# A 128-row, filled convolution stage with two transfer queues, and operand stacks interleaved by row

## The diff under test

- `cw` and both `xa` tiles get 128 rows. Rows 64 to 127 of `cw` are zero, those of `xa` are one, and the convolution matmuls read all 128 rows, with the same result.
- Filling matmuls (128 rows, 512 columns, fp16, result unused) are put in: 5 ahead of the first convolution, 8 after block 0, 1 or 2 after each later one, 3 after the transposes of the first stage, 4 after k1. The warming matmuls go from 14 to 4.
- The normalising terms of block 0 are computed alone and first, with the short steps on VectorE; block 0's shifted x is made by VectorE instead of GpSimd. The wait for the parameters `cp` goes from TensorE.
- The loads of `w_in`, `ln_g` and `ln_b` move from ScalarE's queue to SyncE's. The last large square moves from ScalarE to GpSimd, ahead of two of its power instructions. Side work of VectorE in the blocks moves to one block later.
- Sample 0's eight stack transfers are issued four by SyncE and four by ScalarE.
- Every stack transfer writes rows r, r + 4, r + 8, ... instead of rows 32 r to 32 r + 31. q and k are permuted alike, so the scores are the same.

The diff, with little context; VectorE's moved side work is left out:

```diff
@@ -43,8 +43,8 @@
 CHUNKS = 8
-OPEN = 0
-FILL = (0,) * BLOCKS
+OPEN = 5
+FILL = (8, 1, 1, 1, 2, 1, 1, 1, 2)
 ENTRY = PAIRS * C
@@ -83,7 +83,7 @@
 AHEAD = 2
-WARM = 14
+WARM = 4
 QK = [n for n in USES if n in ("q0", "q1", "k0", "k1")]
@@ -150,7 +150,7 @@
-        cw = sb("cw", [BC, BLOCKS * TAPS, BC])
+        cw = sb("cw", [128, BLOCKS * TAPS, BC])
         cp = sb("cp", [128, 5, BLOCKS])
@@ -185,7 +185,7 @@
-        xa = [sb(f"xa{i}", [BC + 1, N]) for i in range(2)]
+        xa = [sb(f"xa{i}", [128, N]) for i in range(2)]
         xt = sb("xt", [BC, N])
@@ -236,7 +236,7 @@
         ones_set = sem("ones_set")
-        bn_ready = sem("bn_ready")
+        bn_ready, bn_power, cw_set, ld_cp = sem("bn_ready"), sem("bn_power"), sem("cw_set"), sem("ld_cp")
         conv_done = sem("conv_done")
@@ -321,6 +321,12 @@
+        def stack_rows(eng, dst, r, i):
+
+            part = 2 * i + (r % 2 if i else r // 2)
+            eng.dma_start(dst[r:128:4, i].rearrange("p h g n -> p h (g n)"),
+                          qk[:, part].rearrange("p g n -> p (g n)")).then_inc(stacked, 16)
+
         def one_b(a, b):
@@ -371,17 +377,21 @@
             sp.dma_start(xa[0][0:BC, :], x).then_inc(ld_x, 16)
-            sp.dma_start(cp[:], conv_p).then_inc(ld_conv, 16)
-            sp.dma_start(cw[:, TAPS:], conv_w[:, TAPS:]).then_inc(ld_conv_rest, 16)
+            sp.dma_start(cp[:], conv_p).then_inc(ld_cp, 16)
+            sp.dma_start(cw[0:BC, TAPS:], conv_w[:, TAPS:]).then_inc(ld_conv_rest, 16)
             sp.dma_start(bits8[:], c_bits).then_inc(ld_ex, 16)
             sp.dma_start(ow[:], out_w).then_inc(ld_ow, 16)
+            for r in range(2):
+                sp.dma_start(w32[C * r:C * r + C, :], w_in).then_inc(ld_win, 16)
+            for dst, src in ((lng, ln_g), (lnb, ln_b)):
+                sp.dma_start(dst[:], src).then_inc(ld_b, 16)
             sp.dma_start(fb[:, :, 0:C], fin_b).then_inc(ld_b, 16)
+            sp.dma_start(wf[:], w_fin).then_inc(ld_w, 16)
+            sp.dma_start(gb[:], gate_b).then_inc(ld_w, 16)
             for r in range(2):
                 sp.dma_start(pw32[C * r:C * r + C, :], proj_w).then_inc(ld_w, 16)
-            sp.dma_start(wf[:], w_fin).then_inc(ld_w, 16)
-            sp.dma_start(gb[:], gate_b).then_inc(ld_w, 16)
             for dst, src in ((ident, c_ident), (sums, c_sum), (power, c_power), (pb, proj_b)):
@@ -399,11 +409,8 @@
                         sp.wait_ge(work_dve, ring.freed(last))
-                        for r in range(4):
-
-                            part = 2 * i + (r % 2 if i else r // 2)
-                            sp.dma_start(stack[1 - par][D * r:D * r + D, i].rearrange("p h g n -> p h (g n)"),
-                                         qk[:, part].rearrange("p g n -> p (g n)")).then_inc(stacked, 16)
+                        for r in range(2 if b == 0 else 4):
+                            stack_rows(sp, stack[1 - par], r, i)
                 if at(s, 0):
@@ -432,13 +439,16 @@
             keep_busy(OPEN)
-            pe.wait_ge(ld_conv, 32)
+            pe.wait_ge(ld_conv, 16)
             pe.wait_ge(ld_x, 16)
+            pe.wait_ge(ones_set, 2)
+            pe.wait_ge(cw_set, 1)
             for n in range(BLOCKS):
                     pe.wait_ge(ld_conv_rest, 16)
+                    pe.wait_ge(cw_set, 2)
                 cur = xa[n % 2]
@@ -449,7 +459,7 @@
                         mm = pe.matmul(scores[BC * c:BC * c + BC, n % 2, 0, lo - cuts[c][0]:hi - cuts[c][0]],
-                                       cw[:, n * TAPS + k, :], cur[0:BC, lo - sh:hi - sh],
+                                       cw[:, n * TAPS + k, :], cur[:, lo - sh:hi - sh],
                                        start=(t == 0), stop=(t == len(spans[c]) - 1), skip_group_check=True)
@@ -465,7 +475,6 @@
             pe.wait_ge(x_ready, BLOCKS)
-            pe.wait_ge(ones_set, 4)
             pe.wait_ge(ow_ready, 4)
@@ -477,7 +486,7 @@
                         pe.wait_ge(h_copied_a, 1)
-                    pe.matmul(part_bank(i, t), xa[BLOCKS % 2][:, t:N:TT], owc[:, lo:hi, :].rearrange("k b c -> k (b c)"),
+                    pe.matmul(part_bank(i, t), xa[BLOCKS % 2][0:BC + 1, t:N:TT], owc[:, lo:hi, :].rearrange("k b c -> k (b c)"),
                               start=True, stop=True).then_inc(h_done, 1)
@@ -504,6 +513,8 @@
                     mm.then_inc(work_full, 1)
+                    if at(s, -2):
+                        keep_busy(3)
@@ -623,6 +634,8 @@
                         todo[name]()
+                        if at(s, -1) and name == QK[-1]:
+                            keep_busy(WARM)
@@ -636,14 +649,10 @@
-            act.dma_start(cw[:, 0:TAPS], conv_w[:, 0:TAPS]).then_inc(ld_conv, 16)
+            act.dma_start(cw[0:BC, 0:TAPS], conv_w[:, 0:TAPS]).then_inc(ld_conv, 16)
             act.wait_ge(consts_set, 1)
             act.activation(q3[0:1, 0, 0:1], half[0:1, 0:1], ACT.Relu)
-            for r in range(2):
-                act.dma_start(w32[C * r:C * r + C, :], w_in).then_inc(ld_win, 16)
-            for dst, src in ((lng, ln_g), (lnb, ln_b)):
-                act.dma_start(dst[:], src).then_inc(ld_b, 16)
-            act.wait_ge(ld_conv, 32)
+            act.wait_ge(ld_cp, 16)
             for n in range(BLOCKS):
@@ -672,12 +681,6 @@
-            def square_last():
-
-                lo, hi = LATE[2]
-                act.activation(sq[:, lo:hi].rearrange("p b t c -> p (b t) c"),
-                               cen[:, lo:hi, :, 0:C].rearrange("p b t c -> p (b t) c"), ACT.Square).then_inc(ln_a, 1)
-
             def step(s, par, st, ring):
@@ -759,7 +762,10 @@
                         if name == QK[-1] and at(s, -1):
-                            square_last()
+                            for i, last in ((QK_FIRST, QK[1]), (1 - QK_FIRST, QK[3])):
+                                act.wait_ge(work_dve, ring.freed(last))
+                                for r in (2, 3):
+                                    stack_rows(act, stack[nxt], r, i)
@@ -768,12 +774,27 @@
             for i in range(2):
-                dve.memset(xa[i][BC:BC + 1, :], 1.0).then_inc(ones_set, 1)
+                dve.memset(xa[i][BC:128, :], 1.0).then_inc(ones_set, 1)
             dve.memset(ones[:], 1.0).then_inc(ones_set, 1)
             dve.memset(add[:], 0.0).then_inc(ones_set, 1)
-            dve.wait_ge(ld_conv, 32)
+            dve.wait_ge(ld_cp, 16)
+            dve.tensor_scalar(bn_s[:], cp[0:BC, 4, :], EPS, None, ALU.add).then_inc(bn_ready, 1)
+
+            def shifts(lo, hi, power, k):
+
+                dve.wait_ge(bn_power, power)
+                dve.tensor_tensor(bn_s[:, lo:hi], bn_t[:, lo:hi], cp[0:BC, 1, lo:hi], ALU.mult).then_inc(bn_ready, 1)
+                dve.wait_ge(bn_ready, k + 1)
+                dve.tensor_tensor(bn_t[:, lo:hi], bn_s[:, lo:hi], cp[0:BC, 3, lo:hi], ALU.mult).then_inc(bn_ready, 1)
+                dve.wait_ge(bn_ready, k + 2)
+                dve.tensor_tensor(bn_t[:, lo:hi], cp[0:BC, 2, lo:hi], bn_t[:, lo:hi], ALU.subtract).then_inc(bn_ready, 1)
+                dve.wait_ge(bn_ready, k + 3)
+
+            shifts(0, 1, 1, 1)
+            dve.wait_ge(ld_x, 16)
+            dve.tensor_scalar(xt[:], xa[0][0:BC, :], bn_t[:, 0:1], None, ALU.add).then_inc(shifted, 1)
             for n in range(BLOCKS):
@@ -786,30 +807,32 @@
+                if n == 0:
+                    shifts(1, BLOCKS, 2, 4)
...
@@ -961,7 +984,7 @@
                         normalise(dve, 2, 0, part)
-                    dve.wait_ge(ln_a, 2)
+                    dve.wait_ge(sq_done, 3)
                     deviation_args(*LATE[2], 5)
@@ -972,20 +995,15 @@
             pool.wait_ge(consts_set, 2)
-            pool.wait_ge(ld_conv, 32)
-
-            pool.tensor_scalar(bn_s[:], cp[0:BC, 4, :], EPS, None, ALU.add).then_inc(bn_ready, 1)
-            pool.wait_ge(bn_ready, 1)
-            pool.tensor_tensor(bn_t[:], bn_s[:], half[0:BC, 0:BLOCKS], ALU.pow).then_inc(bn_ready, 1)
-            pool.wait_ge(bn_ready, 2)
-            pool.tensor_tensor(bn_s[:], bn_t[:], cp[0:BC, 1, :], ALU.mult).then_inc(bn_ready, 1)
-            pool.wait_ge(bn_ready, 3)
-            pool.tensor_tensor(bn_t[:], bn_s[:], cp[0:BC, 3, :], ALU.mult).then_inc(bn_ready, 1)
-            pool.wait_ge(bn_ready, 4)
-            pool.tensor_tensor(bn_t[:], cp[0:BC, 2, :], bn_t[:], ALU.subtract).then_inc(bn_ready, 1)
-            pool.wait_ge(bn_ready, 5)
-            pool.wait_ge(ld_x, 16)
-            for n in range(BLOCKS):
+            pool.memset(cw[BC:128, 0:TAPS], 0.0).then_inc(cw_set, 1)
+            pool.wait_ge(cw_set, 1)
+            pool.memset(cw[BC:128, TAPS:], 0.0).then_inc(cw_set, 1)
+            pool.wait_ge(cw_set, 2)
+            for lo, hi in ((0, 1), (1, BLOCKS)):
+                pool.wait_ge(bn_ready, 1)
+                pool.tensor_tensor(bn_t[:, lo:hi], bn_s[:, lo:hi], half[0:BC, lo:hi], ALU.pow).then_inc(bn_power, 1)
+            pool.wait_ge(bn_ready, 7)
+            for n in range(1, BLOCKS):
                 geq(pool, x_ready, n)
```

(20 more changed lines are left out.)

## The program it belongs to

```python
for i in range(9):                                   # tokenizer
    h = relu(conv1d(x, conv_w[i], dilation=2**i) + conv_b[i])
    scale = bn_gamma[i] * rsqrt(bn_var[i] + eps)
    x = x + h * scale + (bn_beta[i] - bn_mean[i] * scale)
h = transpose(conv1d(x, out_w) + out_b)              # 16 x 375 x 64
n = layernorm(h)                                     # attention reads its own layernorm of n
q, k, v = split(layernorm2(n) @ W_qkv.T)             # 8 heads of 32
attn = softmax(q @ k.T * 32**-0.5)
out = einsum('bhij,bhid->bhjd', attn, v) * sigmoid(n @ W_gate.T + b_gate)
h = h + n + out @ W_final.T + b_final
z = layernorm(h)
gate = sigmoid(z @ proj_w.T + proj_b) > 0.5          # 8 experts
y = h + (sign(z) @ sign(gate-weighted sum of the experts)) * scale
```

## The kernel as it stood

| | before |
|---|---|
| time, median of 3 runs | 446.3 us (444.66 to 446.93) |
| the profiled execution, its time and its span | 445.09 us, 443.3 us |
| PE, DVE, ACT, POOL busy, share of the span | 87%, 80%, 75%, 61% |
| first convolution matmul starts | 5.97 us |
| first projection matmul (L480) starts | 43.37 us |
| first stack transfer is issued, first score matmul starts | 61.2 us, 75.0 us |
| all waits for a stack transfer to land, over the whole span | 20.9 us, 14 times |
| ACT busy, DVE busy from 100 to 400 us | 278.3 us, 283.7 us |

### One profiled run, no edit

One profiled execution on the slowest core, in us unless ns is written; L12 is line 12 of the kernel. 1 busy time (PEld: TensorE's weight loads), 2 busy tenths in 40 slices (PEclk: granted clock), 3 DMA queues, 4 the chain that ended last, 5 costly groups with the idle time before them and its releaser, 6 DMA issues.

```text
span 443.3 us, 9312 instructions
## 1 busy us (share of the span) xinstructions
PE 387.2 (87%) x3064; PEld 222.7 (50%) x3064; DVE 355.7 (80%) x853; ACT 333.6 (75%) x1046; POOL 268.6 (61%) x438
## 2 busy tenths in 40 slices
PE   1999984689899989999999999999999999987662
PEld 1434432234465645565555564656556565544562
DVE  3344743978899989999999999999999999987530
ACT  1344351799999988999999999999999989887000
POOL 3342458225657867677768676767777645556552
PEclk9999997899999999999999999999999999999556
DMA  7000047677694869595978787878868695941340
GB/s 156 5 1 1 0 59 82 87 147 102 130 190 146 122 169 147 151 147 172 120 190 121 186 141 169 148 157 168 147 176 128 164 146 164 133 151 55 101 150 9
DMA packets 29866, 54.71 MB, mean 123 GB/s; under 512 B 4361, under 2 KB 23129, under 8 KB 29818
## 3 DMA queue, kind: packets, MB, share of 16 engines
q1 hardware_dynamic: 22378, 28.38, 43.4%
q0 software_dynamic: 6912, 25.17, 17.7%
q10 hardware_dynamic: 528, 0.58, 0.6%
HBM read 26.95 MB, written 2.58 MB: 67 GB/s over the span
## 4 chain that ended last, share of the span: by engine, by line
POOL 43%; issue 23%; PE 17%; ACT 6%; DVE 5%; DMA 4%; SPq 1%; POOLq 1%; DVEq 0%
POOL entry L1048 8%; POOL vn L1023 6%; ACT probs L749 4%; PE scores L425 4%; PE scores L451 4%; POOL z L1036 3%; POOL st L1030 3%; POOL zsp L364 2%; DMA stack<-qk 2%; POOL yo L1068 2%; POOL yo L1066 2%; POOL zsg L1038 2%; PE scores L480 2%; POOL x L1032 2%; POOL cen L366 2%
## 5 line engine op out<-in xcount | busy, mean ns | idle before, releaser
L749 ACT ACTIVATE probs<-scores,mx 125x375 f32<-125x375 f32 x384 | 220.0, 588 | 32.0 <-DVE mx L936 29.9
L936 DVE TENSOR_REDUCE mx<-scores 125x1 f32<-125x375 f32 x384 | 189.0, 535 | 19.9 <-PE scores L601 18.5
L601 PE MATMUL scores<-stack 128*125 128x375 f16 x384 | 118.6, 349 | 15.8 <-ACT probs L749 8.1
L1023 POOL TENSOR_TENSOR vn<-vv,ri 125x128 f32<-125x128 f32 x96 | 38.2, 398 | 98.0 <-DVE ri L922 97.9
L601 PEld LDWEIGHTS scores<-stack 128*125 128x125 f16 x384 | 47.9, 137 | 76.0 <-ACT probs L749 51.1
L749 ACT ACTIVATION_READ_ACCUMULATOR probs<-scores,mx 125x1 f32 x384 | 84.2, 219 | 0.0
L904 DVE TENSOR_TENSOR entry<-entry,sgn 125x1024 f16<-125x1024 f16 x96 | 77.0, 819 | 5.8 <-DMA entry<-sign_table,idx 5.8
L583 PE MATMUL attend<-probs,vn 125*32 125x375 f32 x768 | 78.0, 494 | 2.0 <-POOL vn L1023 1.9
L564 PE MATMUL work<-ident,entry 125*128 125x125 f16 x768 | 62.2, 229 | 7.2 <-DVE entry L904 7.1
L564 PEld LDWEIGHTS work<-ident,entry 125*128 125x128 f16 x768 | 53.1, 105 | 14.4 <-DVE entry L904 10.5
L1048 POOL DMA_INDIRECT entry<-sign_table,idx x48 | 47.5, 990 | 18.0 <-issue 14.6
(11 more groups left out here) (137 smaller groups left out, 627.3 us busy)
## 6 DMA issues: line engine op xcount, KB each, us to landing
stack<-qk SPq DMA_DIRECT2D x128, 187.5 KB, 6.3
out<-yo SPq DMA_DIRECT2D x16, 93.8 KB
sign_table<-table SPq DMA_DIRECT2D x1, 1024.0 KB, 8.4
entry<-sign_table,idx POOLq DMA_INDIRECT x48, 5.7
w<-in_w_in ACTq DMA_DIRECT2D x2, 256.0 KB, 5.2
cw<-in_conv_w SPq DMA_DIRECT2D x1, 384.0 KB, 6.6
ow<-in_out_w SPq DMA_DIRECT2D x1, 260.0 KB
bits<-in_c_bits SPq DMA_DIRECT2D x1, 128.0 KB
```

The lines of the kernel that those rows point to most:

```text
L601: pe.matmul(scores[0:TP, i // 2, i % 2, 0:N], slots[:, 0, i, hg, TP * t:TP * t + TP], slots[:, 1, i, hg, :], start=True, stop=True).then_i ...
L749: act.activation(probs[:, g % SLOTS, i, :], scores[0:TP, h % 2, i % 2, 0:N], ACT.Exp, scale=-1.0, bias=mx[:, g % SLOTS, i:i + 1], accum_ou ...
L936: dve.tensor_reduce(mx[:, k // 4 % SLOTS, k % 4:k % 4 + 1], scores[0:TP, k // 2 % 2, k % 2, 0:N], AX.X, ALU.min).then_inc(max_ready, 1)
L1023: pool.tensor_tensor(vn[:, g % SLOTS], vv[which][:, t, 128 * hg:128 * hg + 128].rearrange("p (h d) -> p h d", d=D), ri[:, g % SLOTS, :].un ...
```

## Timing with the edit

New time over old: 0.9452, so faster.

| | before | after |
|---|---|---|
| time, median | 446.61 us | 420.91 us (420.0 to 425.0) |
| ratio after to before, formed from the single executions and not from the medians | | 0.9452, 95% interval 0.9395 to 0.951 |
| the profiled execution, its time and its span | 445.09 us, 443.3 us | 425.0 us, 422.4 us |

The kernel is 25.7 us faster by the medians; the two profiled executions lie 20.1 us apart, as the profiled one of after was the slowest of its executions.

A forecast was written before the change was run, and what follows sets the result against it. Taken as bounds: one dependent chain, mostly TensorE, up to the first score matmul at 75.0 us, then ScalarE and VectorE. Terms -13, -4, -1, -3 and 0 to -2 sum to -21 to -23 on 446.3: 424 us, range 412 to 438.

The forecast's parts named there:

- TensorE's level in the convolution blocks: Convolution blocks: TensorE at its higher level from block 1 or 2 on, 2.4 instead of 4.07 us each, -13 us over eight.
- the interleaved rows: Sample 0's eight first stack transfers: two queues halve the issuing and interleaved rows spread the writes, together -3 us.
- the output projection: Output projection after the convolution blocks: then paced by copies, -4 us.
- The opening: Start of the kernel: shorter normalising chain saves under 2 us, eight fillers after block 0 cost it again, sum 0.
- The loop: Loop from 90 to 390 us, bound by ScalarE and VectorE: the interleaved rows give 0 to -2 us.
- q and k: Projections to q and k: -1 us.
- The rival: Convolution blocks: 8-row table matmuls keep the level low, fillers add to the chain, 448 us; chance of slower 0.07.

## Review

### Why the prediction was right, and which of its steps missed

The forecast was 424 us, from 412 to 438; the time is 420.9 us. The direction and the total were right. The parts:

**Main cause: TensorE's level in the convolution blocks.** The forecast was that 128-row convolutions and full-array fillers would raise TensorE from 1.2 to 2.4 GHz from block 1 or 2 on, and take 13 us off eight blocks (4.07 to 2.4 us each). The blocks became 2.48 us and their stretch 11.1 us shorter, at a granted clock of 1.00. It is shown by removal: without the fillers of the convolution part the blocks went back to 4.07 us and the kernel took 434.4 us, 13.5 more; with 64-row convolutions and all the fillers it took 438.7 us, 17.8 more. The forecast spoke of both parts together, and both are needed. The fillers at the start brought the level up even with 64-row convolutions, but it was lost at 14 us and did not come back up to the end of the projection; with 128 rows and without these fillers it was never reached there. In the kernel before, TensorE was busy for 48.0 of the 52.0 us from 5.9 to 57.9 us, mostly with operands of 64, 8 and 65 rows, and the 375-column matmuls that followed still stood 0.31 us apart. The Trainium skill, page "TensorE: Matmul & The Clock Gate", Part 1, says that activity releases a clock that is throttled by default. The kernel after agrees, as its level rose behind work that was put in; the kernel before does not, if activity is read as being busy, and there the measurement decides.

**Second cause: the interleaved rows.** The forecast gave the eight first stack transfers -3 us, for two queues and the spread of the writes together. The term was too small and its parts were weighed wrongly. From the first issue to the first score matmul the stretch fell from 13.8 to 8.3 us, -5.5. The interleave does all of it: alone, on the kernel before, it made this stretch 8.0 us, the last 3.0 of them warming matmuls, and the kernel 8.2 us faster (437.95 us); taken out of the changed kernel with both queues kept, the stretch was 13.9 us and the time 427.4. With the interleave and one queue the stretch was 6.9 us. The second queue is no help, for ScalarE's issues are themselves work in program order, as the chain of the kernel after shows (ACTq is ScalarE's sequencer, which issues the transfers):

```profile
48.24 0.84 ACTq L327
...
49.12 0.63 ACTq L327
...
49.78 0.67 ACTq L327
...
50.49 0.58 ACT gate L701
```

The gate, which TensorE's next values wait for, starts only after the last issue, 2.4 us after ScalarE's copies were done, and the first score stands behind those values in TensorE's order. That the second queue gains nothing rests on one traced execution of each kind.

The Trainium skill, page "SBUF — State Buffer", section "Door 1: The DMA port swizzle", says that a transfer's bandwidth depends on how many of the 16 ports its rows reach, and that rows 0 to 31 reach 8 of them. Worked out from its formula, every block of 32 adjacent rows reaches 8 ports, and every fourth row of 128 reaches all 16. The traces agree, with more than a factor of two in the time to land (6.3 to 2.5 us in the median) and 43.4% to 20.0% in the engines' busy share; the ports themselves no run shows.

**The step that failed: the output projection, -4 us forecast, -0.2 measured.** The forecast let the higher level last into the projection and had only copies pace it there. The level fell at about 28 us, in the last block, and the projection with its 65-row and 8-row operands ran at 0.50 (1.2 GHz) for all of its 12.7 us. With its operands widened to 128 rows the level came back within it and it took 8.1 us, so the size of the term was possible and the condition for it missing. TensorE was busy for 7.89 of these 8.1 us, so even then copies were not the pace. Right behind, TensorE waited 3.5 us for VectorE's normalising; the first scores still came 3.6 us earlier, and the kernel took 419.5 us, 1.5 less by the medians, which is not told apart.

**The opening, 0 forecast, -2.7 us measured.** The forecast set the shorter normalising chain, worth under 2 us, against eight fillers. In the kernel before, block 1 waits for the parameters, then for block 0's normalising terms and its shifted x. Both steps became shorter. From the landing of the parameters to the end of the shifted x it takes 1.8 us where it took 4.5. And the parameters themselves land sooner, which the forecast left out (first before, then after):

```profile
cp<-in_conv_p SPq DMA_DIRECT2D x1, 22.5 KB, 4.5
cp<-in_conv_p SPq DMA_DIRECT2D x1, 22.5 KB, 2.3
```

In the kernel before, ScalarE issued the two large loads of `w_in` at the same time as the parameters were issued; after, they come later on SyncE's queue. With those loads left in place and only the stack rows changed, the parameters took 3.9 us. That the moved loads are the cause was not tested by itself. The first convolution starts at 3.69 us instead of 5.97; that TensorE no longer waits for the parameters is little of it, as VectorE already uses them at 3.88. Without fillers block 1 starts at 6.98 us, with them at 8.48 in this execution. What the fillers cost hangs on when the level rises: in the traced executions of two kernels that differ from this one only at the stack transfers, the eight behind block 0 took 1.90 us, not 2.79, and block 1 started at 6.98 and 6.92 us.

**The loop, 0 to -2 forecast.** It became 0.7 us shorter between the profiled executions, and 1.7 us shorter with the interleave alone on the kernel before; with blocks of 32 rows put back in the changed kernel it was 330.5 us, against 330.3. Transfers that land in 2.5 instead of 6.3 us are worth little where ScalarE is busy for 278.7 of 300 us (80 to 380 us) with or without them.

**q and k, -1 forecast, -0.2 measured.** Three new fillers of 1.28 us stand in front of them, and the level rose only among them: the first matmuls there still stood 0.31 us apart, the later ones 0.16.

**The rival,** that the 8-row table matmuls between the convolutions keep the level low (448 us), did not come about in the changed kernel as a whole, but the level is not safe from it. In one execution with the same work on TensorE it fell for 9.8 us in the middle of the convolutions (granted clock 0.50 from 11.7 to 21.5 us), and in another the projection still had 0.68 on average, not 0.50. The first made blocks 1 to 8 last 26.1 us and not 21.0, the second made the projection last 9.6 us and not 12.7. Each is of the size by which the executions of the changed kernel lie apart (420.0 to 425.0). That this is what parts them fits, but was not shown: only one of them was traced, and it took as long (425.0 us) as these two (424.9 each), which lost in one stage and gained in another.

In steps from the kernel before to the kernel after: the interleave alone 8.2 us; all other changes but the fillers of the convolution part 3.5 us (434.4 against 437.95), mostly the opening by the traces; these fillers, and with them the level, 13.5 us. Such steps sum to the whole by construction (25.2 of 25.7, with the kernel before at 446.14 us beside these runs), so the sum is no proof of its own. Left open: which of the fillers are needed once the level is up, which property of a filler counts, as they differ from the convolution's matmuls in several, and why the level falls in the last block.

### What to carry to other kernels

A TensorE that is busy is not a TensorE at its higher level: compare the spacing of like matmuls early and late in the trace, and where the early part is at half rate, widen its operands to 128 rows with zeros and start it with full-array fillers; here neither was enough without the other. Look at more than one execution, as the level need not take the same course in each. Then ask of each following stage whether its own operands keep the level, and which engine becomes the last to arrive when they do. Spread the rows that a transfer writes over the whole partition range before giving it a second queue, and don't issue transfers from an engine whose next result the chain waits for.

### What the hardware showed that was not expected

- 128-row convolution matmuls with 64-column weights, in turn with the 8-row table matmuls and then the 65-row projection, without a gap in TensorE's busy time from 7 to 52 us, did not bring the higher level at all (434.4 us, without the fillers of the convolution part). It came behind three full-array fillers and the first 128-row projection matmuls: the 375-column matmul at 54.55 us took 0.50 us, the next ones 0.35 and 0.32.
- In all five traced executions with the fillers at the start, the level was up within 11 us, but not at the same place: twice before the eight fillers behind block 0 (1.90 us for the eight), twice among them (2.79 and 2.82 us), once, with 64-row convolutions, behind them (3.60 us).
- Two executions with the same work on TensorE up to there differ in where the level falls: in one it was 0.50 from 11.7 to 21.5 us and came back without any gap in TensorE's work, and blocks 1 to 8 took 26.1 us against 21.0.
- The granted clock reads 1.00 at the start of a trace, though matmuls there run at half rate (up to 62.5 us in the kernel before; from 0 to 52 us without the fillers).
- A load of 22.5 KB took 4.5 us to land with two large loads issued beside it on another queue, and 2.3 us with those loads behind it.
- A table pair of 8-row matmuls and a 128-row convolution slow down alike at the lower level (1.15 against 0.62 us, 2.07 against 1.10).
